# A two-layer attention kernel: stacks cleared elsewhere, keys transposed per pair of batches, values projected once per key

## The chip, the cores and the metric

One Trainium2 chip, one core. The metric is the device time of one execution in microseconds. TensorE is PE in the profile, VectorE DVE, ScalarE ACT, GpSimd POOL, SyncE SP.

## The reference

Sixteen batches of 256 tokens with 128 channels, each with a context of 64 tokens, go through two layers.

```python
# layer 0, 16 heads of 8
xn = rmsnorm(x); q = xn @ Wq; k, v = ctx @ Wkv
linear = q_phi @ (k_phi^T v) / (q_phi @ sum(k_phi))      # Taylor features of q @ Wqf, k @ Wkf
k_win, v_win = xn @ Wwin                                  # token t sees t-64 .. t
window = softmax(q @ k_win^T / sqrt(8), masked) @ v_win
x = x + concat(linear, window) @ Wout
# layer 1, 16 heads of 64, over the 64 context tokens
q, k, v = rope(x @ W1q), rope(ctx @ W1k), ctx @ W1v
x = layernorm(x + softmax(q @ k^T / 8 + mask) @ v @ Wo)
```

## The kernel before, in words

**Stages.** A batch goes through four stages: L (load and norm), A (first layer's projections, split into three bf16 parts that are written to DRAM and read back as stacks), B (first layer's attention, window and linear), C (second layer). Step s works on batch s in L, s-1 in A, s-2 in B and s-3 in C, so there are 19 steps. Batches lie in buffers of two parities. Second-layer keys and values are projected for a pair of batches at once, items P.k0, P.k1 (keys, with the rotation on VectorE and GpSimd) and P.v0 to P.v3, in even steps. What is done with them for one batch is K: K.kT (transposed keys) and K.vo (values moved by DMA).

**Order.** The work of a step is a list of items written out by hand, one list each for steps 1, 2, 3, 16, 17, 18, one for the other even and one for the other odd steps. Every engine runs through the same list and issues its own part of each item, in that order; SyncE issues all DMAs the same way. So an item can hold only what follows on the same engine. An item that TensorE fills takes the next of eight PSUM banks (the ring, 512 fp32 columns each); TensorE waits until the bank's last user has drained it. `name:j` means half j of the tokens (for A, L, P, K a plain index).

**The start.** Step 0 loads weights (SP, L382), the first batch is loaded before them. In step 1 the first batch goes through A. After the items of step 1 come the preparations of step 1: `prepare_values` (TensorE L508 and L516, ScalarE L721 and L724) makes the product of the second layer's Wv and Wo out of `ka` and `kb`; it needs `consts` 6, given by VectorE's cast of `window` (L1027). VectorE's `split_values` (L1026 on) casts `ident_b` and `window`, clears the stacks of parity 0 (`clear`, L845 to L848: qst, kst, qlin, klin), subtracts for the value weights (L1031), clears those of parity 1 and splits the weights of the second layer's q and k (L839). GpSimd clears its own buffers (L1056) and makes the rests of these splits (L1104). The reads of the stacks (A.rd, L450 to L464) wait for `stacks_cleared`. kst is cleared to -1, the others to 0; qst is issued as 2048 32-bit elements per partition, kst as 4096 of bf16.

**A.** A.xT transposes the batch (L537, L538); VectorE makes xnT and its two parts xnU, xnL (L881 to L888). A.qk is q and k_win (L494 to L496, used by every three-product group), ScalarE rounds hi (L746) and mid (L749), VectorE rest (L895) and lo (L899). A.enc is the linear attention's key side (L569, L570), with ehi, erest (L911), emid, elo (L919) in the same way, and in the first batch also its weights. A.w0, A.w1, A.w2 write the parts to DRAM (L387).

**First layer's values, A.vw.** A query block of 64 tokens sees 128 keys, its own 64 and the 64 before, so four overlapping windows of 128 tokens lie in a batch. xnT has 64 zero columns in front, and TensorE projects each window (L552), four products of 128 x 128 x 128 fp32, so most tokens are projected twice. ScalarE copies the bank into vw in one instruction (L752). VectorE is not in this item.

**Second layer's keys, K.kT.** For one batch TensorE transposes its 64 rows of `ka` in eight pieces (L593 as a product, L595), and ScalarE writes the bank twice into kbd, each time with one head of a pair zeroed by `sel` (L770). VectorE makes the mask row in this item (L937). B.s and B.t are window scores (L603 to L629), B.pv their output (L639), C.s the second layer's scores with kbd (L690, L692), C.y its output (L707), C.p transposes of probabilities (L699).

## Time and profile before

| | us |
|---|---|
| median of three runs (lowest, highest) | 617.72 (617.53, 619.55) |
| the profiled execution | 618.72 |
| its span, first to last instruction | 616.9 |
| TensorE / VectorE / ScalarE / GpSimd busy | 555.6 / 487.4 / 374.1 / 307.3 |

Every row below is of the one profiled execution. A matmul's recorded length includes its way through the array, so the pitch from one to the next is shorter; the chain of waits gives pitches. fp32 products and loads appear as two records each, fp32 transposes as one.

### The profile page before, as it was taken

The page shows a single profiled execution, that of the slowest core. Times are in us where ns is not written, and L with a number is a line of the kernel's source. Part 1 is how long each engine was busy: PE and PEld are TensorE (multiplying, and loading weights), DVE is VectorE, ACT ScalarE, POOL GpSimd, SP SyncE. Part 2 cuts the span into 40 slices and gives each one's busy share as a digit, 9 for nine tenths or more (in the row PEclk, how much of TensorE's full clock was granted, in tenths as well). Part 3 has the DMA queues.
Part 4 walks back from the last instruction along what each step waited for, and adds up shares of the span by engine and source line. Part 5 has one row for each costly group of instructions (what it writes and reads, how often), then busy time and mean ns, then how long its engine had stood idle before and what let it go on. Part 6 is the DMA issues. An engine that isn't in the chain of part 4 may idle for free.

```text
span 616.9 us, 17370 instructions
## 1 busy us (share of the span) xinstructions
PE 555.6 (90%) x6493; PEld 467.9 (76%) x6493; DVE 487.4 (79%) x1152; ACT 374.1 (61%) x793; POOL 307.3 (50%) x337
## 2 busy tenths in 40 slices
PE   2618899999999999999999999999999999999764
PEld 2516668888887888788887888788888888787653
DVE  2696387889889897989788988989698988877663
ACT  1303586576848594858667584859476775858421
POOL 2120264647456573747364655657374746465313
PEclk9999899999999999999999999999999999999956
DMA  6391928484585649283938459474929285661000
GB/s 206 98 111 54 125 72 120 91 137 76 103 131 93 79 115 143 82 104 85 134 89 124 70 104 137 82 87 118 138 78 113 56 135 89 105 98 41 10 0 11
DMA packets 151129, 59.28 MB, mean 96 GB/s; under 512 B 83334, under 2 KB 148614, under 8 KB 151046
## 3 DMA queue, kind: packets, MB, share of 16 engines
q1 hardware_dynamic: 151046, 58.17, 56.6%
q8 instruction: 53, 0.87, 0.7%
q14 instruction: 30, 0.25, 0.2%
...
## 4 chain that ended last, share of the span: by engine, by line
PE 67%; DVE 20%; issue 5%; POOL 2%; ACT 2%; DMA 1%; SPq 1%; DVEq 0%; POOLq 0%; ACTq 0%
PE ring L707 9%; PE ring L692 7%; PE ring L639 5%; PE ring L699 5%; DVE mx L943 5%; PE ring L625 4%; PE ring L629 3%; PE ring L494 3%; PE ring L666 3%; PE ring L496 3%; PE ring L495 3%; PE ring L603 2%; PE ring L606 2%; DVE qT L976 2%; PE ring L647 2%
## 5 line engine op out<-in xcount | busy, mean ns | idle before, releaser
L1088 POOL TENSOR_TENSOR pex<-pex,rsum 128x512 f32<-128x512 f32 x64 | 66.5, 1042 | 132.7 <-DVE rsum L1006 132.7
L820 ACT COPY qs<-ring 64x512 f32<-64x512 f32 x128 | 74.2, 580 | 50.6 <-PE ring L496 46.4
L1080 POOL TENSOR_TENSOR qs<-qs,sinT 128x512 f32<-128x512 f32 x60 | 76.9, 1281 | 23.3 <-ACT qs L820 23.3
L1083 POOL TENSOR_TENSOR qT<-qT,qs 128x512 f32<-128x512 f32 x60 | 76.9, 1282 | 13.1 <-DVE qT L976 5.5
L943 DVE TENSOR_REDUCE mx<-ring 128x4 f32<-128x512 f32 x128 | 80.5, 674 | 1.0 <-PE ring L606 1.0
L692 PEld LDWEIGHTS ring<-kbd,qT 128*128 128x128 f32 x512 | 69.9, 198 | 2.4
L796 ACT ACTIVATE pt<-ring 128x512 f32<-128x512 f32 x128 | 69.0, 599 | 4.0 <-PE ring L629 3.1
L692 PE MATMUL ring<-kbd,qT 128*128 128x128 f32 x512 | 70.0, 281 | 0.0
L707 PE MATMUL ring<-vo,pT 128*128 128x128 f32 x512 | 64.9, 281 | 0.8 <-ACT pT L829 0.8
L707 PEld LDWEIGHTS ring<-vo,pT 128*128 128x128 f32 x512 | 61.3, 196 | 1.5 <-issue 1.0
L825 ACT ACTIVATE pex<-pex 128x512 f32<-128x512 f32 x64 | 40.5, 633 | 30.1 <-DVE pex L996 30.0
L989 DVE TENSOR_REDUCE mx<-ring 128x8 f32<-128x512 f32 x64 | 43.6, 681 | 14.0 <-PE ring L692 13.8
L829 ACT COPY pT<-ring 128x512 f32<-128x512 f32 x64 | 37.0, 590 | 27.8 <-PE ring L699 27.4
L606 PEld LDWEIGHTS ring<-kst,qst 112*128 112x128 bf16 x512 | 39.7, 97 | 15.7 <-issue 0.2
L629 PEld LDWEIGHTS ring<-qst,kst 114*128 114x128 bf16 x512 | 39.5, 97 | 15.7
L625 PE MATMUL ring<-ident_b,window 128*128 128x512 bf16 x128 | 48.9, 382 | 1.7 <-DMA qst<-feat 1.6
L606 PE MATMUL ring<-kst,qst 112*128 112x128 bf16 x512 | 49.6, 218 | 0.0
L629 PE MATMUL ring<-qst,kst 114*128 114x128 bf16 x512 | 49.5, 218 | 0.0
L603 PE MATMUL ring<-window,ident_b 128*128 128x512 bf16 x128 | 49.3, 385 | 0.0
L1003 DVE TENSOR_REDUCE lsum<-pex 128x8 f32<-128x512 f32 x64 | 43.3, 677 | 5.0 <-ACT pex L825 4.1
L699 PE MATMUL ring<-ident,pex 128*128 128x128 f32 x256 | 38.6, 278 | 8.9 <-POOL pex L1088 8.3
L976 DVE TENSOR_TENSOR qT<-ring,cosT 128x512 f32<-128x512 f32 x64 | 43.1, 681 | 3.6 <-ACT qs L820 3.2
...
## 6 DMA issues: line engine op xcount, KB each, us to landing
...
```

The costliest lines, as they stand in the source:

```text
L606: last = mm(r[:, 128 * k:128 * k + 128], qst[p][0:KS, h, j, :, :].rearrange("r e t -> r (e t)"), kst[p][0:KS, h, 128 * j:128 * j + 128], s ...
L625: mm(r, window[:, j, 0, :], ident_b[:, :].rearrange("k (a t) -> k a t", a=1).broadcast_to([128, 4, 128]), start=True, stop=False)
L629: last = mm(r[:, 128 * k:128 * k + 128], kst[p][0:KT, h, 128 * j:128 * j + 128], qst[p][0:KT, h, j, :, :].rearrange("r e t -> r (e t)"), s ...
L692: last = mm(r[:, 128 * k:128 * k + 128], qT[:, 4 * i + k, 128 * j:128 * j + 128], kbd[p][:, 4 * i + k, :], start=False, stop=k == 3)
L699: last = tr(r[:, 128 * k:128 * k + 128], pex[:, i, 128 * k:128 * k + 128], ident[:, :])
L707: last = mm(r[:, 0:128], pT[:, k // 4, k % 4, :], vo[p][:, k, :], start=k == 0, stop=k == PAIRS - 1)
L796: nc.scalar.activation(pt[:, j, 4 * g:4 * g + 4, :].rearrange("r h t -> r (h t)"), r, ACT.Exp, scale=float(HD0) ** -0.5).then_inc(ring_dra ...
L820: last = cp(qs[64 * e:64 * e + 64, n % 2, :], r[64 - 64 * e:128 - 64 * e, :])
L943: v.tensor_reduce(out=mx[:, j, 4 * g:4 * g + 4], in_=r.rearrange("t (h r) -> t h r", r=128), axis=AX.X, op=ALU.max).then_inc(ring_drained[ ...
L1080: g.tensor_tensor(out=part, in0=part, in1=sin, op=ALU.mult).then_inc(c_qp, 1)
L1083: g.tensor_tensor(out=qT[:, 2 * n:2 * n + 2, :], in0=qT[:, 2 * n:2 * n + 2, :], in1=part, op=ALU.add).then_inc(c_qr, 1)
L1088: g.tensor_tensor(out=pex[:, i, :].rearrange("t (h s) -> t h s", s=S), in0=pex[:, i, :].rearrange("t (h s) -> t h s", s=S), in1=rs, op=ALU ...
```

## The change

- `clear` on VectorE is divided: `clear_q` (qst) and `clear_k` (kst, qlin, klin). Parity 0 is cleared as VectorE's first work, parity 1 inside A.enc of step 1, qst before and the rest after the block product. kst is filled through a 32-bit view, 2048 elements that each hold -1 twice. The casts of `ident_b` and `window` move from `split_values` into A.enc of step 1.
- K.kT goes. P.t0 and P.t1 transpose the keys of both batches (128 rows) in four pieces each, and ScalarE writes kbd of both parities, two parities by two heads, four activations of 128 x 256 for each item. K.m keeps the mask row.
- A.vw projects each token once (two products), and five ScalarE copies place the results in vw. xnT loses its zero columns, and GpSimd one memset for each parity.
- All order lists are new. In step 1, q and k come before the encoder block and L.load after A.w2.

```diff
-CLEARED = (9, 17)
+CLEARED = (8, 15)
...
     1: items("""
-        A.xT:0 A.enc:0 A.vw:0 A.emid:0 A.elo:0 A.qk:0 A.rest:0 A.mid:0 L.load:0 A.w0:0 A.lo:0 A.w1:0 A.w2:0
+        A.xT:0 A.qk:0 A.rest:0 A.mid:0 A.enc:0 A.w0:0 A.lo:0 A.emid:0 A.elo:0 A.w1:0 A.vw:0 A.w2:0 L.load:0
         L.norm:0 A.load:0 A.rd:0"""),
     2: items("""
-        A.xT:0 A.load:0 A.qk:0 A.vw:0 A.rest:0 A.enc:0 P.v0:1 B.s0:0 B.s1:0 A.mid:0 B.s2:0 B.s3:0 B.s0:1
-        A.emid:0 A.w1:0 A.w0:0 P.v1:1 B.s1:1 B.s2:1 B.lin0:0 B.s3:1 B.m:0 A.lo:0 A.elo:0 A.w2:0 B.lin1:0
-        B.lin2:0 B.lin3:0 B.m:1 P.k0:0 P.k1:0 L.load:0 B.lpv:0 B.t0:0 B.t1:0 B.t2:0 B.t3:0 B.t0:1 B.t1:1
-        B.t2:1 B.t3:1 B.pv:0 B.o:0 B.norm:0 L.norm:1 B.pv:1 B.cT:0 B.o:1 A.rd:0 P.v2:1 B.norm:1 B.op:0
-        B.cT:1 P.v3:1 B.op:1 B.xT:0 B.xT:1 K.vo:1 K.kT:1"""),
+        A.xT:0 A.load:0 A.qk:0 A.rest:0 A.enc:0 P.v0:1 B.s0:0 B.s1:0 A.w0:0 A.emid:0 A.mid:0 B.s2:0 A.vw:0
+        B.s3:0 B.s0:1 B.s1:1 B.m:0 A.elo:0 B.s2:1 B.lin0:0 B.lin1:0 B.s3:1 A.w1:0 A.lo:0 A.w2:0 P.v1:1
+        B.lin2:0 P.k0:0 L.load:0 B.m:1 B.lin3:0 B.t0:0 B.t1:0 P.k1:0 B.t2:0 B.t3:0 A.rd:0 B.lpv:0 B.pv:0
+        B.t0:1 B.t1:1 B.t2:1 B.o:0 B.t3:1 K.m:1 B.norm:0 L.norm:1 P.v2:1 P.v3:1 B.pv:1 B.cT:0 P.t0:0
+        B.o:1 K.vo:1 B.norm:1 B.op:0 B.cT:1 B.xT:0 B.op:1 P.t1:0 B.xT:1"""),
     3: items("""
-        A.xT:0 L.load:0 C.q0:0 C.q1:0 K.kT:1 B.s0:0 B.s1:0 B.s2:0 B.s3:0 B.s0:1 B.s1:1 C.q2:0 A.enc:0
-        A.qk:0 B.m:0 A.rest:0 B.lin0:0 A.w0:0 C.q3:0 B.s2:1 A.emid:0 B.s3:1 B.lin1:0 B.lin2:0 A.mid:0 C.s0:0
-        B.lin3:0 B.t0:0 C.d0:0 B.m:1 B.t1:0 C.e0:0 A.lo:0 A.elo:0 C.n0:0 B.lpv:0 C.s1:0 B.t2:0 C.d1:0
...
     "even": items("""
...
+        B.s0:0 B.s1:0 B.s2:0 B.s3:0 C.q0:0 A.xT:0 B.s0:1 B.s1:1 C.q1:0 K.m:1 B.m:0 B.lin0:0 B.s2:1
+        C.q2:0 A.qk:0 A.rest:0 P.v0:1 A.enc:0 B.lin1:0 B.lin2:0 A.load:0 B.s3:1 A.w0:0 C.q3:0 A.mid:0 A.lo:0
+        L.load:0 A.vw:0 C.s0:0 B.m:1 B.t0:0 B.t1:0 C.d0:0 A.emid:0 B.t2:0 B.t3:0 P.k0:0 C.e0:0 C.n0:0
+        P.v1:1 P.v2:1 A.w1:0 C.s1:0 C.d1:0 B.lin3:0 B.t0:1 A.elo:0 B.t1:1 A.w2:0 C.e1:0 A.rd:0 C.n1:0
+        L.norm:1 B.t2:1 B.lpv:0 B.pv:0 C.p0:0 B.t3:1 C.s0:1 C.d0:1 B.o:0 B.norm:0 C.p1:0 C.s1:1 C.d1:1
+        C.e0:1 C.n0:1 B.pv:1 B.cT:0 B.o:1 C.e1:1 C.n1:1 B.norm:1 C.y:0 B.op:0 P.k1:0 C.p0:1 B.cT:1
+        C.p1:1 P.t0:0 B.xT:0 B.op:1 C.fin:0 C.y:1 P.v3:1 K.vo:1 B.xT:1 P.t1:0 C.fin:1"""),
...
     "odd": items("""
...
+        L.load:0 A.xT:0 B.s0:0 C.q0:0 B.s1:0 C.q1:0 A.vw:0 B.s2:0 B.s3:0 B.s0:1 B.s1:1 B.lin0:0 C.q2:0
+        A.qk:0 K.vo:1 A.rest:0 B.m:0 B.lin1:0 B.s2:1 B.lin2:0 B.lin3:0 B.s3:1 C.q3:0 A.enc:0 A.w0:0 B.m:1
+        C.s0:0 A.mid:0 C.d0:0 A.emid:0 B.t0:0 B.t1:0 B.t2:0 A.elo:0 A.lo:0 C.e0:0 B.lpv:0 C.n0:0 B.t3:0
+        C.s1:0 C.d1:0 L.norm:1 B.t0:1 A.w1:0 B.pv:0 C.e1:0 C.n1:0 B.t1:1 B.t2:1 B.o:0 B.norm:0 B.t3:1
+        C.p0:0 C.s0:1 C.d0:1 B.cT:0 C.p1:0 C.s1:1 C.e0:1 C.d1:1 B.pv:1 C.e1:1 C.n0:1 A.w2:0 C.n1:1
+        B.op:0 B.o:1 B.norm:1 A.rd:0 C.y:0 C.fin:0 B.xT:0 K.m:1 A.load:0 C.p0:1 B.cT:1 C.p1:1 B.op:1
         C.y:1 B.xT:1 C.fin:1"""),
...
@@ -289,7 +289,7 @@
         junk = sb("junk", [128, D])
         ssq, ms, rstd0 = sb("ssq", [128, NJ]), sb("ms", [128, NJ]), sb("rstd0", [128, NJ])
         xs = sb("xs", [128, NJ, D])
-        xnT = two("xnT", [D, W + T])
+        xnT = two("xnT", [D, T])
         ctxT = two("ctxT", [D, 2, S])
         xnU, xnL = sb("xnU", [D, T]), sb("xnL", [D, T])
         ctxU, ctxL = sb("ctxU", [D, 2, S]), sb("ctxL", [D, 2, S])
@@ -548,8 +548,8 @@
                         if b.h == 0:
                             pe.wait_ge(cleared, CLEARED[p])
                         pe.wait_ge(a_xnT, b.at(1, 1))
-                        for n in range(4):
-                            last = mm(r[:, 128 * n:128 * n + 128], xnT[p][:, W * n:W * n + 128], wwin_s[:, D:2 * D],
+                        for n in range(NJ):
+                            last = mm(r[:, 128 * n:128 * n + 128], xnT[p][:, 128 * n:128 * n + 128], wwin_s[:, D:2 * D],
                                       start=True, stop=True)
                         last.then_inc(ring_filled[bank], 1)
                     if name == "A.enc":
@@ -585,14 +585,11 @@
                             drained(pe, ring_drained, st, "A.xT", 0, own=bank)
                         mm3(r, ctxU[:, :, :].rearrange("c a s -> c (a s)"), ctxL[:, :, :].rearrange("c a s -> c (a s)"),
                             wvo_r[:, 0, n, :], wvo_r[:, 1, n, :]).then_inc(ring_filled[bank], 1)
-                    if name == "K.kT":
-                        pe.wait_ge(k_kr, b.same(2, 2))
-
-
-                        rows = slice(S * p, S * p + S)
-                        mm(r[:, 0:S], ka[rows, 0, 0:128], ident[rows, rows], start=True, stop=True)
-                        for k in range(1, PAIRS):
-                            last = tr(r[:, S * k:S * k + S], ka[rows, k // 4, 128 * (k % 4):128 * (k % 4) + 128], ident[rows, rows])
+                    if name in ("P.t0", "P.t1"):
+                        i = int(name[-1])
+                        pe.wait_ge(k_kr, b.same(2, i + 1))
+                        for k in range(4):
+                            last = tr(r[:, 128 * k:128 * k + 128], ka[:, i, 128 * k:128 * k + 128], ident[:, :])
                         last.then_inc(ring_filled[bank], 1)
 
 
@@ -749,9 +746,18 @@
                         cp(mid[:, QK], rest[:, :]).then_inc(a_mid, 1)
                     if name == "A.vw":
                         act.wait_ge(ring_filled[bank], fill)
-                        last = cp(vw[p][:, 0:NJ * 2 * PAIRS * 3 * VC].rearrange("r (x c) -> r x c", c=3 * VC)[:, :, 0:3 * VC]
-                                  .rearrange("r x (o c) -> r x o c", c=VC)[:, :, 0:3:2, 0:HD0],
-                                  r.rearrange("r (x o d) -> r x o d", o=2, d=HD0))
+                        to = vw[p][:, 0:NJ * 2 * PAIRS * 3 * VC].rearrange("r (x c) -> r x c", c=3 * VC).rearrange("r x (o c) -> r x o c", c=VC)
+
+                        def place(at, j, e, rows):
+                            x = (2 * j + e) * PAIRS
+                            return cp(to[at, x:x + PAIRS, 0:3:2, 0:HD0],
+                                      r[rows, 128 * (j if at.start or e else j - 1):][:, 0:128].rearrange("r (x o d) -> r x o d", o=2, d=HD0))
+
+                        for k in range(NJ):
+                            place(slice(0, 128), k, 1, slice(0, 128))
+                            last = place(slice(64, 128), k, 0, slice(0, 64))
+                            if k:
+                                last = place(slice(0, 64), k, 0, slice(64, 128))
                         last.then_inc(ring_drained[bank], 1)
                     if name == "A.enc":
                         if b.first:
@@ -764,10 +770,12 @@
                     if name == "A.emid":
                         act.wait_ge(a_erest, b.at(1, 1))
                         cp(mid[:, EN], erest[:, :]).then_inc(a_emid, 1)
-                    if name == "K.kT":
+                    if name in ("P.t0", "P.t1"):
+                        i = int(name[-1])
                         act.wait_ge(ring_filled[bank], fill)
-                        for e in range(2):
-                            last = nc.scalar.activation(kbd[p][:, :, S * e:S * e + S], r.rearrange("d (k s) -> d k s", s=S), ACT.Identity,
+                        for q, e in itertools.product(range(2), range(2)):
+                            last = nc.scalar.activation(kbd[q][:, 4 * i:4 * i + 4, S * e:S * e + S],
+                                                        r.rearrange("d (k b s) -> d b k s", b=2, s=S)[:, q, :, :], ACT.Identity,
                                                         scale=sel[:, e:e + 1])
                         last.then_inc(ring_drained[bank], 1)
                     if name in ("P.v0", "P.v1", "P.v2", "P.v3"):
@@ -841,11 +849,18 @@
             v.memset(minus_half[:, :], -0.5).then_inc(consts, 1)
             v.memset(ones_col[:, :], 1.0).then_inc(consts, 1)
 
-            def clear(p):
+            def clear_q(p):
                 v.memset(qst[p][:, :, :, :, :], 0.0).then_inc(stacks_cleared, 1)
-                v.memset(kst[p][:, :, :], -1.0).then_inc(stacks_cleared, 1)
+
+            def clear_k(p):
+
+                twice = float(np.array([0xBF80BF80], np.uint32).view(np.float32)[0])
+                v.memset(kst[p][:, :, :].rearrange("r h t -> r (h t)").bitcast(F32), twice).then_inc(stacks_cleared, 1)
                 v.memset(qlin[p][:, :, :], 0.0).then_inc(stacks_cleared, 1)
                 v.memset(klin[p][:, :, :], 0.0).then_inc(stacks_cleared, 1)
+
+            clear_q(0)
+            clear_k(0)
 
             def split_first(st):
                 dve.wait_ge(loaded[0], n_loaded[0])
@@ -878,14 +893,14 @@
                             v.tensor_scalar(xs[:, k, :], xa[p][:, k, :], rstd0[:, k:k + 1], None, ALU.mult).then_inc(a_xs, 1)
                     if name == "A.xT":
                         dve.wait_ge(ring_filled[bank], fill)
-                        v.tensor_scalar(xnT[p][:, W:W + T], r[:, 0:T], nw_s[:, :], None, ALU.mult).then_inc(a_xnU, 1)
+                        v.tensor_scalar(xnT[p][:, :], r[:, 0:T], nw_s[:, :], None, ALU.mult).then_inc(a_xnU, 1)
                         upper(ctxU[:, p, :], r[:, T:T + S]).then_inc(a_ctxU, 1)
                         dve.wait_ge(a_xnU, b.at(2, 1))
-                        upper(xnU[:, :], xnT[p][:, W:W + T]).then_inc(a_xnU, 1)
+                        upper(xnU[:, :], xnT[p][:, :]).then_inc(a_xnU, 1)
                         dve.wait_ge(a_ctxU, b.at(1, 1))
                         v.tensor_tensor(out=ctxL[:, p, :].bitcast(F32R), in0=r[:, T:T + S], in1=ctxU[:, p, :], op=ALU.subtract)
                         dve.wait_ge(a_xnU, b.at(2, 2))
-                        v.tensor_tensor(out=xnL[:, :].bitcast(F32R), in0=xnT[p][:, W:W + T], in1=xnU[:, :], op=ALU.subtract).then_inc(a_xnT, 1)
+                        v.tensor_tensor(out=xnL[:, :].bitcast(F32R), in0=xnT[p][:, :], in1=xnU[:, :], op=ALU.subtract).then_inc(a_xnT, 1)
                         last = v.tensor_copy(ctxT[p][:, :, :], r[:, T:T + S].rearrange("c (a s) -> c a s", a=1).broadcast_to([D, 2, S]))
                         last.then_inc(ring_drained[bank], 1)
                     if name == "A.rest":
@@ -904,8 +919,10 @@
                             v.memset(ones3[0:3, :], 1.0).then_inc(consts, 1)
                             v.tensor_copy(qfT[:, 1:H0, :], qfT[:, 0:1, :].broadcast_to([FD, H0 - 1, HD0])).then_inc(consts, 1)
                             v.tensor_copy(kfT[:, 1:H0, :], kfT[:, 0:1, :].broadcast_to([FD, H0 - 1, HD0])).then_inc(consts, 1)
+                            clear_q(1)
                             dve.wait_ge(prep_pe, 1)
                             v.tensor_tensor(out=bd[:, :], in0=r[:, 0:128], in1=blocks[:, :], op=ALU.mult).then_inc(prep_ev, 1)
+                            clear_k(1)
                         dve.wait_ge(a_ehi, b.at(1, 1))
                         wait(dve, a_elo, b.at(1, 0))
                         v.tensor_tensor(out=erest[:, :], in0=r[:, 0:S], in1=hi[:, EN], op=ALU.subtract).then_inc(a_erest, 1)
@@ -914,6 +931,9 @@
                             src = r[q, S:S + D].rearrange("s (k e d) -> s k e d", e=2, d=HD0)
                             last = v.tensor_copy(vbd[p][q, :, 9 * e:9 * e + HD0], src[:, :, e, :])
                         last.then_inc(ring_drained[bank], 1)
+                        if b.first:
+                            v.tensor_copy(ident_b[:, :], ident[:, :])
+                            v.tensor_copy(window[:, :, 0, :], window_f[:, :, :]).then_inc(consts, 1)
                     if name == "A.elo":
                         dve.wait_ge(a_emid, b.at(1, 1))
                         v.tensor_tensor(out=lo[:, EN], in0=erest[:, :], in1=mid[:, EN], op=ALU.subtract).then_inc(a_elo, 1)
@@ -932,7 +952,7 @@
                         one = "s (a d) -> s a d"
                         rope(ka[:, i, :], kb[:, i, :], r, coskm[:, :].rearrange(one, a=1),
                              sinkm[:, :].rearrange(one, a=1), ring_drained[bank])
-                    if name == "K.kT":
+                    if name == "K.m":
                         dve.wait_ge(in_m[p], b.same(32, 32))
                         v.tensor_scalar(mrow[p][0:3, :], mrow_u[p][:, :], -1.0, big3[:, :], ALU.add, ALU.mult).then_inc(k_mrow, 1)
 
@@ -1023,14 +1043,10 @@
                         v.tensor_scalar(zn[:, :], z[:, :], mv[:, 0:1], rstd1[:, :], ALU.subtract, ALU.mult).then_inc(c_zn, 1)
 
             def split_values(st):
-                v.tensor_copy(ident_b[:, :], ident[:, :])
-                v.tensor_copy(window[:, :, 0, :], window_f[:, :, :]).then_inc(consts, 1)
-                clear(0)
                 for n in range(4):
                     dve.wait_ge(prep_ev, 6 + n)
                     v.tensor_tensor(out=wvo_r[:, 1, n, :].bitcast(F32R), in0=ring[:, 2 + n, :], in1=wvo_r[:, 0, n, :],
                                     op=ALU.subtract).then_inc(w_rest, 1)
-                clear(1)
                 dve.wait_ge(loaded[3], n_loaded[3])
                 for part, src in ((w1k_r, qs[:, :, :].rearrange("c a n -> c (a n)")), (w1q_r, qT[:, 0:4, :].rearrange("c k t -> c (k t)"))):
                     upper(part[:, 0, :], src).then_inc(w_upper, 1)
@@ -1049,7 +1065,7 @@
 
             def clear(p):
                 n = 1 if p == 0 else CLEARED[0]
-                for part, value in ((mrow[p][:, :], 0.0), (xnT[p][:, 0:W], 0.0), (vw[p][:, :], 0.0),
+                for part, value in ((mrow[p][:, :], 0.0), (vw[p][:, :], 0.0),
                                     (values(p)[:, :, HD0:VC], 1.0), (values(p)[:, :, 2 * VC + HD0:3 * VC], 1.0), (vbd[p][:, :, :], 0.0),
                                     (vbd[p][0:64, :, HD0:HD0 + 1], 1.0), (vbd[p][64:128, :, 2 * HD0 + 1:2 * HD0 + 2], 1.0)):
                     wait(pool, cleared, n)
```

## Rows read from the trace of the kernel before

**Rows 1.** The page: busy time of each engine, share of the span, instructions.
```profile
PE 555.6 (90%) x6493; PEld 467.9 (76%) x6493; DVE 487.4 (79%) x1152; ACT 374.1 (61%) x793; POOL 307.3 (50%) x337
```

**Rows 2.** Windows: busy time (count) of PE, PEld, DVE, ACT, POOL; PEclk, DMA, GB/s.
```profile
34.00:48.00 14.00, 1.00 (x4) 0.48 (x4) 12.80 (x12) 0.00 (x0) 4.99 (x2) 1.00 1.06 108
222.50:289.38 66.88, 66.05 (x809) 56.09 (x808) 57.93 (x141) 45.99 (x98) 38.30 (x41) 1.00 0.60 105
550.00:588.00 38.00, 32.54 (x394) 27.26 (x394) 28.61 (x61) 23.98 (x47) 18.55 (x20) 0.97 0.16 35
```

**Rows 3.** The chain of waits in order of time, 289 to 358: start, us, what.
```profile
289.38 0.89 PE ring L552 x8
...
341.92 0.87 PE ring L699 x8
...
345.95 0.36 PE ring L593 x2
346.31 0.43 PE ring L595 x7
```

**Rows 4.** Who waited for whom, TensorE: us in total, times, longest.
```profile
PE ring L494 <- DVE xnL L888: 13.0, 1, 13.0
```

**Rows 5.** VectorE in order of time, 0 to 60: start, us, instruction.
```profile
6.04 0.17 DVE L875 TENSOR_SCALAR ms<-ssq 128x2 f32<-128x2 f32 x1 [5.15 <-ACT junk L739]
...
9.58 0.41 DVE L888 TENSOR_TENSOR xnL<-xnT,xnU 128x256 fp32r<-128x256 f32 x1
...
15.30 0.23 DVE L911 TENSOR_TENSOR erest<-ring,hi 128x64 f32<-128x64 f32 x1 [3.02 <-ACT hi L763]
...
18.66 0.69 DVE L895 TENSOR_TENSOR rest<-ring,hi 128x512 f32<-128x512 f32 x1 [0.90 <-ACT hi L746]
...
34.17 1.76 DVE L845 MEMSET qst<- 128x2048 uint32 x1 [0.38 <-issue]
36.73 3.47 DVE L846 MEMSET kst<- 128x4096 bf16 x1 [0.80 <-issue]
...
41.74 0.63 DVE L839 CAST w1k_r<-qs 128x1024 fp32r<-128x1024 f32 x1
...
45.37 2.42 DVE L888 TENSOR_TENSOR xnL<-xnT,xnU 128x256 fp32r<-128x256 f32 x1
```

**Rows 6.** The chain of waits, 44 to 92: start, us, what.
```profile
49.49 1.71 PE ring L552 x8
```

**Rows 7.** Groups by line and shape: busy us, mean ns, idle before.
```profile
L770 ACT ACTIVATE kbd<-ring,sel 128x512 f32<-128x512 f32 x32 | 20.2, 683 | 18.6 <-PE ring L595 18.1
...
L806 ACT ACTIVATE lT<-ring,eps_col 128x256 f32<-128x256 f32 x32 | 13.4, 476 | 2.3 <-PE ring L647 2.3
...
L739 ACT ACTIVATE junk<-xa 128x128 f32<-128x128 f32 x32 | 10.1, 317 | 0.5
...
L752 ACT COPY vw<-ring 128x512 f32<-128x512 f32 x16 | 9.7, 607 | 5.8 <-PE ring L552 5.5
...
L759 ACT COPY wt<-ring 128x128 f32<-128x128 f32 x1 | 0.3, 265 | 6.3 <-DVE wt L908 6.3
```

**Rows 8.** ScalarE in order of time, 308 to 350.
```profile
318.20 1.17 ACT L820 COPY qs<-ring 64x512 f32<-64x512 f32 x2 [0.54 <-PE ring L496]
```

**Rows 9.** All engines in order of time, 0 to 60.
```profile
14.61 0.43 SPq L424 DMA_DIRECT2D xa<-in_x  x1
...
16.38 0.56 PE L494 MATMUL ring<-xnU,wq_r 128*128 128x256 f32 x1
...
20.97 0.97 SPq L387 DMA_DIRECT2D stack<-lo  x2
...
24.45 0.58 ACT L721 COPY pex<-ring 128x512 f32<-128x512 f32 x1 [3.71 <-PE ring L508]
...
42.51 2.65 POOL L1104 TENSOR_TENSOR w1k_r<-qs,w1k_r 128x1024 fp32r<-128x1024 f32 x1 [18.27 <-DVE w1k_r L839]
```

**Rows 10.** DMA issues: count, KB each, median us from issue to landing.
```profile
xa<-in_x SPq DMA_DIRECT2D x16, 128.0 KB, 3.3
```

52 lines of the change are left out of this document (21 added, 31 removed), and 2 rows, old and new, of the table RINGED.

## The prediction

> **What bounds the kernel now.** I read the page's busy shares first: TensorE is busy for 90% of the span, VectorE for 79%, ScalarE 61%, GpSimd 50% [rows 1]. A share says nothing of stages, so next the windows [rows 2]. In the steady part a pair of batches (an even and an odd step) takes 66.88 us and TensorE is busy for 66.05 of them, so about 0.8 us per pair is idle; VectorE has 57.93, ScalarE 45.99. In the start, 34 to 48 us, it is the other way round: TensorE 1.0 us, VectorE 12.8. In 550 to 588, the last step that still has the first layer, TensorE has 32.54 of 38 us, so about 5.5 us there are waits. Third, the chain of waits in order of time: over a steady pair nearly every piece is a TensorE instruction behind the one before it, so there an instruction taken off TensorE shortens the pair by its pitch, not by its recorded length. The pitches I need are in [rows 3]. Last, who waited: TensorE's one long wait is 13.0 us, for VectorE's xnL of the second batch [rows 4]. Its cause is in VectorE's order of time [rows 5]: the clearing of the second set of stacks runs from 34.17 to 41.74 us, and only then come the weight splits and that batch's xnT, xnU, xnL.
>
> **The change, part by part.**
>
> *First layer's values.* Per batch eight TensorE records (four fp32 products of two passes) become four. The eight have a pitch sum of 0.89 us [rows 3], so 0.445 goes per batch. Batches 2 to 15 lie in steps 3 to 16, all in the full stretch: 14 x 0.445 = 6.2 us. For batch 0 I count nothing: its products move behind other work and nobody waits for them. For batch 1 the group took 1.71 us, at half pace, straight after the long wait [rows 6]; it now has half the columns and stands about 3 us of work later, so between 0.45 and 0.86 remain, and I count 1.0 gone.
> The price is on ScalarE: one copy of 0.607 us becomes five copies of 128 columns or half the partitions, 0.265 each [rows 7]. 5 x 0.265 = 1.33, so 0.72 more per batch. Whether they overlap decides: two copies of 64 partitions each take 1.17 us together [rows 8], which is two full lengths, and these five change partitions too, so I take no overlap. The Trainium skill (ScalarE: Activation LUTs, on what ACT_TABLE_LOAD and ACTIVATE cost) says that ACTIVATEs in a row overlap by about 93 ns. By it the five would hold the engine for 0.95 us and the price would be 0.35.
>
> *Second layer's keys.* Before, each batch has two pieces of 0.36 and 0.43, so 0.79 us [rows 3]. After, a pair has eight full transposes; eight of the same kind take 0.87 [rows 3]. Of the 16 old groups one lies in step 17, among waits, and is worth nothing. 15 x 0.79 - 8 x 0.87 = 4.9 us, of which I keep 4.8. On ScalarE four activations of 0.683 per pair become eight of 256 columns; the nearest row is an activation of that size, 0.476 [rows 7]. 8 x 0.476 - 4 x 0.683 = 1.08 us more. With the copies ScalarE has 45.99 + 1.08 + 1.44 = 48.5 us per pair of some 65.3, so it stays covered; the activations stand beside the last output products of a step and the next step's first score products, and the first user of the keys comes a third of a step later. The mask row stays one VectorE instruction, only moved. K.vo's two DMAs move too, but stay behind the copy they wait for.
>
> *The stacks.* VectorE's clear of one set takes 7.57 us from its first start to the next work (34.17 to 41.74), and kst's 4096 elements are 3.47 of it [rows 5]. As 2048 elements it should be half, 1.74, so a set takes 5.84. The first set now runs from 0.9 to about 6.7 us, where VectorE was idle until 6.04: the first batch is 0.7 late. The second set runs inside step 1. If that were all, 7.57 us would go, for the 13.0 us wait would lose the whole block.
> But something else moves, and this is the step in which I choose. L.load of step 1 (the second batch's x and context) was SP's first item after the weights, at 14.61 us. It now stands behind A.w2, which waits for both lo tiles. ScalarE's L.norm waits for that load, and in ScalarE's queue the copies of the value preparation stand behind L.norm; before, the first ran at 24.45 [rows 9]. I walk the new step 1. xnL ends at 9.99 + 0.7 = 10.7. The q and k block took from 16.38 to the end of rest at 19.35 [rows 5, 9]: 2.97, so 13.6. Then the encoder block: VectorE's small feature copies 0.5 (an estimate), qst's clear (2.56 from its start to kst's start [rows 5]), the block product 0.3: 17.0. The rest of the clear, 5.84 - 2.56 = 3.3, ends at 20.3, and erest comes then (before at 15.30 [rows 5]). vbd, the two casts, lo and elo are about 2.1 (an estimate: lo is of rest's size, 0.69, the others are smaller): 22.4. A.w2's two issues take 0.97 [rows 9]: 23.4. The load lands 3.3 us after its issue [rows 10]: 26.7, context a little later, 27.0. Two squares of 0.317 [rows 7] with their accumulator reads, about 1.0: 28.0. So the copy at 24.45 comes at about 27.9, 3.45 late, and the chain behind it (the value products, the splits, the second batch's transposes) is as before. Net gain 7.57 - 3.45 = 4.1 us. Bounds: 7.6 if the load does not hold the copies, and nothing if the second clear (0.8 us pauses included) is as slow as before and w2 is held up again. I take the walk, since every link of it has a row.
> What is late next: xnL took 2.42 us while GpSimd split weights, against 0.41 alone [rows 5, 9]. GpSimd starts that on VectorE's casts as before, so the slowness stays. The stack reads (A.rd) of the first batch waited for the clearing too; they come earlier and their users later, so nothing there.
>
> *The order lists.* Every list is new. Walking the new even and odd lists with eight ring banks and the pitches of each engine, I find TensorE held only for tenths of a microsecond, as now, so I count 0.8 us of idle per pair as before. Step 18 keeps the order on each engine; step 17 is rearranged, and I leave its 5.5 us of waits as they are.
>
> **Sum.** 6.2 + 1.0 + 4.8 + 4.1 = 16.1 us. The profiled execution took 618.72 us (span 616.9), so it would come to 602.6; the median of the runs, 617.72, is 1.0 below it and comes to 601.6, rounded to 601.5.
>
> **The rivals.**
> 1. *The start keeps the whole clear.* The load of the second batch lands before ScalarE gets there, or the clears run faster than their old pauses suggest. 7.6 instead of 4.1: about 598; with a little idle of the steady part gone as well, 593 to 598. For it: the link from erest to A.w2 in my walk is partly an estimate. Against: the queue order above.
> 2. *The cover is thinner than it looks.* VectorE has 57.93 of 66.88 us per pair [rows 2] and runs without a pause through the first 18 us of an even step; with TensorE 1.6 us shorter VectorE is 89% busy, and half of the steady saving may come back as waits for its drained banks: 11.0 / 2 = 5.5 back, and some of the start's gain with it, 607 to 610.
> 3. *Slower than before.* Place: ScalarE in the first third of each step. The five value copies stand in front of B.m:1's copy, which releases the shift DMA, and of the exponentials that free ring banks; the keys' activations stand in front of the query copies from which GpSimd's two 1.3 us operations follow. TensorE then stops on a full ring. Seven pairs would each have to lose 16.1 / 7 = 2.3 us more than now to be level; at 3.2 us per pair, every extra ScalarE microsecond and a shift DMA exposed, 16.1 is overdone by 6.3: 624. Against it: ScalarE is idle for 21 us per pair now, and the extra is 2.5.
> 4. *It does not do what it says:* the VectorE block only moves, since the same chain of step 1 is lengthened by as much as step 2 loses. Then the start gives 0 and the products alone 12.0: 605.7.
>
> **How the numbers follow.** Forecast 0.50; rival 1 0.20; rival 4 0.08; rival 2 0.15; rival 3 0.05; and 0.02 that the effects cancel to within 0.3% (1.9 us, about what a measurement of this kernel can tell from no change). Everything but the last two is faster: 0.93; same 0.02; slower 0.05. The range goes from 592 (rival 1 with its bonus) to 610 (rival 2); outside lie rival 3, the cancelling case and the tails of rivals 1 and 2, together under 0.2.
>
> **What would show it.** Right: value products of four records at 0.45 us per batch in the chain; eight transposes in 0.87 per pair; a steady pair of 65.2 to 65.5 us with TensorE idle under 1 us; kst's clear near 1.75 us; TensorE's wait for xnL down from 13.0 to between 8 and 10 at the same place while the value preparation starts 3 us later; ScalarE at about 48.5 us per pair. Wrong: a pair above 66 us with waits of TensorE for ScalarE or VectorE; the preparation copy still at 24 us (rival 1); ScalarE's five copies far from 1.33 us; a shift DMA wait in front of L625 in every step (rival 3).

## The result and the profile after

The kernel after took 614.72 us (median of 11 runs, 612.03 to 617.17), the kernel before beside it 619.55 (11 runs). The ratio is 0.9919, 95% interval [0.9891, 0.9948]: faster by 5 us, where 16 were forecast, and outside the range.

The page of the kernel after, busy time of each engine (as in [rows 1]):

```profile
PE 544.4 (89%) x6349; PEld 461.6 (75%) x6349; DVE 476.8 (78%) x1152; ACT 392.4 (64%) x889; POOL 309.6 (50%) x335
```

TensorE has 11.2 us less to do, as planned, and the span fell by 2.4 (616.9 to 614.5). The windows of three steady pairs (columns as in [rows 2]), and then of two stretches within the second:

```profile
196.95:267.03 70.08, 65.85 (x790) 56.41 (x790) 57.01 (x141) 48.12 (x111) 38.57 (x40) 0.98 0.64 101
267.03:336.21 69.18, 65.75 (x790) 56.14 (x790) 57.03 (x141) 48.20 (x111) 38.56 (x40) 0.98 0.66 103
336.21:404.64 68.43, 64.69 (x791) 55.06 (x790) 57.25 (x141) 48.30 (x111) 38.77 (x40) 1.00 0.61 101
310.00:314.10 4.10, 2.00 (x19) 1.63 (x17) 4.10 (x9) 3.16 (x6) 3.42 (x3) 1.00 0.01 4
315.30:318.90 3.60, 3.60 (x19) 2.82 (x18) 3.35 (x10) 2.47 (x5) 2.84 (x3) 0.53 0.03 6
```

A pair takes 68.4 to 70.1 us, not the 65.3 forecast and not the 66.88 of before. TensorE idles for 3.4 to 4.2 of them. Who waited, TensorE (as in [rows 4]):

```profile
PE ring L494 <- DVE ctxT L904: 11.3, 6, 2.1
PE ring L537 <- DVE xs L893: 8.3, 1, 8.3
PE ring L494 <- DVE xnL L903: 6.5, 2, 5.0
```

The first row is new. One of its six waits, with VectorE and GpSimd in order of time:

```profile
310.60 0.47 DVE L896 TENSOR_SCALAR xnT<-ring,nw_s 128x256 f32<-128x256 f32 x1
...
311.01 1.28 POOL L1099 TENSOR_TENSOR qT<-qT,qs 128x512 f32<-128x512 f32 x1
...
311.12 1.32 DVE L847 CAST xnU<-xnT 128x256 fp32r<-128x256 f32 x1
...
312.25 1.31 POOL L1096 TENSOR_TENSOR qs<-qs,sinT 128x512 f32<-128x512 f32 x1
...
312.50 1.34 DVE L903 TENSOR_TENSOR xnL<-xnT,xnU 128x256 fp32r<-128x256 f32 x1
313.77 0.28 DVE L904 COPY ctxT<-ring 128x128 f32<-128x128 f32 x1
...
314.10 0.39 PE L494 MATMUL ring<-xnU,wq_r 128*128 128x256 f32 x1 [2.10 <-DVE ctxT L904]
```

VectorE's xnU and xnL take 0.28 and 0.58 us in the steady odd steps. Here they start just behind a GpSimd operation, and each is recorded until just after that operation ends (312.29 and 313.56). The new even list puts A.xT behind C.q0, and so these two beside GpSimd's query rotation. TensorE stands for 2.10 us, and runs at a granted clock of 0.53 (the 1.2 GHz level) from 315.3 to 318.9, 3.60 busy us. The same wait of 2.10 or 2.11 ends at 175.50, 245.43, 314.10, 383.82 and 451.71. Behind four of the five the clock falls like this for 3.4 us; behind the one at 383.82 it stays at 1.00:

```profile
451.80:455.20 3.40, 3.40 (x13) 3.11 (x14) 3.40 (x8) 1.13 (x2) 1.67 (x2) 0.50 0.01 1
383.80:387.40 3.60, 3.58 (x28) 3.21 (x29) 3.60 (x8) 2.46 (x5) 1.76 (x2) 1.00 0.01 1
```

The start went better than forecast. VectorE in the first 7 us, and TensorE's first product of the second batch (as in [rows 4, 5]):

```profile
3.42 1.76 DVE L858 MEMSET kst<- 128x2048 f32 x1 [0.38 <-issue]
...
6.72 0.10 DVE L890 TENSOR_SCALAR ms<-ssq 128x2 f32<-128x2 f32 x1
```

```profile
41.36 0.58 PE L494 MATMUL ring<-xnU,wq_r 128*128 128x256 f32 x1 [5.02 <-DVE xnL L903]
```

It stands at 41.36, before at 47.84. The second layer's first output product starts at 90.39, before at 100.84. So the first part of the run gained 10.5 us, and the rest (516.1 before, 524.1 after) lost 8.1.

### The profile page after: what moved, and what is told of

It is laid out like the page before. It is cut to its first block, busy times and chain, and to the rows that moved or that the text cites. A ratio compares the mean times of both kernels' runs of the same rounds, so it can differ in the third digit from the quotient of the medians.

```text
span 614.5 us, 17180 instructions
## 1 busy us (share of the span) xinstructions
PE 544.4 (89%) x6349; PEld 461.6 (75%) x6349; DVE 476.8 (78%) x1152; ACT 392.4 (64%) x889; POOL 309.6 (50%) x335
## 4 chain that ended last, share of the span: by engine, by line
PE 63%; DVE 15%; issue 8%; ACT 7%; DMA 3%; POOL 2%; SPq 1%; DVEq 0%; POOLq 0%; ACTq 0%
PE ring L704 9%; PE ring L689 7%; PE ring L636 5%; PE ring L696 4%; PE ring L622 4%; PE ring L626 4%; PE ring L494 4%; PE ring L496 3%; PE ring L495 3%; DMA qst<-feat 3%; PE ring L663 3%; DVE mx L963 3%; ACT qs L828 3%; PE ring L644 2%; PE ring L687 2%
## 5 line engine op out<-in xcount | busy, mean ns | idle before, releaser
L1096 POOL TENSOR_TENSOR qs<-qs,sinT 128x512 f32<-128x512 f32 x60 | 78.3, 1305 | 27.1 <-ACT qs L828 27.1
L804 ACT ACTIVATE pt<-ring 128x512 f32<-128x512 f32 x128 | 70.3, 592 | 5.2 <-PE ring L626 5.0
L996 DVE TENSOR_TENSOR qT<-ring,cosT 128x512 f32<-128x512 f32 x64 | 43.7, 684 | 16.1 <-ACT qs L828 16.0
L626 PEld LDWEIGHTS ring<-qst,kst 114*128 114x128 bf16 x512 | 39.5, 97 | 15.7
L696 PE MATMUL ring<-ident,pex 128*128 128x128 f32 x256 | 39.9, 279 | 7.4 <-POOL pex L1104 6.4
```

The lines of the kernel that those rows point to most:

```text
L626: last = mm(r[:, 128 * k:128 * k + 128], kst[p][0:KT, h, 128 * j:128 * j + 128], qst[p][0:KT, h, j, :, :].rearrange("r e t -> r (e t)"), s ...
L696: last = tr(r[:, 128 * k:128 * k + 128], pex[:, i, 128 * k:128 * k + 128], ident[:, :])
L804: nc.scalar.activation(pt[:, j, 4 * g:4 * g + 4, :].rearrange("r h t -> r (h t)"), r, ACT.Exp, scale=float(HD0) ** -0.5).then_inc(ring_dra ...
L1096: g.tensor_tensor(out=part, in0=part, in1=sin, op=ALU.mult).then_inc(c_qp, 1)
```

## The experiments

All were timed in five rounds; the kernel before stood at 619.06 to 620.25 beside them. "To even" is the steady stretch from an odd step's first output product to that of the following even step, "to odd" the other one; a pair is both. Between kernels with the new and with the old lists only the pair compares. Each figure is the length that recurs in the one profiled execution; single stretches are longer, in e6 one to odd by 4.1 us. Not all ran on the same chip, so the ratio to the kernel before beside them is the better comparison.

| kernel | median (runs) | ratio, 95% | to even + to odd |
|---|---|---|---|
| before | 619.55 (11) | 1 | 33.97 + 32.92 |
| after | 614.72 (11) | 0.9919 [0.9891, 0.9948] | 68.4 to 70.1 |
| e2: xnU, xnL from PSUM | 598.98 (6) | 0.9655 [0.9623, 0.9686] | 65.5 to 66.3 |
| e1: A.xT first | 609.07 (6) | 0.9816 [0.9784, 0.9848] | 66.8 to 67.8 |
| e7: e2, old lists in steps 1 to 3 | 595.63 (6) | 0.9600 [0.9569, 0.9631] | 65.5 to 66.0, one 67.2 |
| e11: e7, A.rest later | 596.60 (6) | 0.9631 [0.9596, 0.9666] | 66.0 to 66.5, one 67.1 |
| e3: before + clears | 609.12 (6) | 0.9824 [0.9793, 0.9855] | 33.98 + 32.93 |
| e5: e3 + values | 607.03 (5) | 0.9776 [0.9745, 0.9807] | 33.96 + 33.30 |
| e6: e3 + keys | 619.73 (12) | 0.9969 [0.9937, 1.0002] | 33.98 + 34.14 |
| e4: e3 + values + keys | 615.67 (11) | 0.9939 [0.9912, 0.9967] | 33.98 + 34.14 |
| e8: e4, PSUM | 611.58 (5) | 0.9854 [0.9823, 0.9884] | 34.04 + 34.13 |
| e9: e6, keys apart | 620.65 (12) | 1.0016 [0.9991, 1.0042] | 33.96 + 34.10 |
| e10: e5, mask row late | 606.18 (4) | 0.9787 [0.9748, 0.9826] | 33.96 + 33.30 |
| e13: e3, elo and lo late | 603.03 (6) | 0.9744 [0.9715, 0.9772] | 33.26 + 32.92 |
| e12: e5, elo and lo late | 610.24 (6) | 0.9860 [0.9831, 0.9890] | 34.06 + 33.30 |
| e14: e12, PSUM | 607.00 (6) | 0.9818 [0.9787, 0.9849] | 34.14 + 33.30 |
| e15: e12, value copies later | 614.05 (7) | 0.9912 [0.9874, 0.9950] | 34.41 + 33.30 |
| e16: e15, PSUM | 610.93 (6) | 0.9875 [0.9839, 0.9911] | 34.46 + 33.31 |

**Is it the neighbour or the place?** e2 leaves every instruction where it is and changes where two of them read. The wait of xnU for xnT, which it no longer reads, goes with it:

```
-                        dve.wait_ge(a_xnU, b.at(2, 1))
-                        upper(xnU[:, :], xnT[p][:, :]).then_inc(a_xnU, 1)
+                        v.tensor_scalar(xnU[:, :].bitcast(F32R), r[:, 0:T], nw_s[:, :], None, ALU.mult).then_inc(a_xnU, 1)
...
-                        v.tensor_tensor(out=xnL[:, :].bitcast(F32R), in0=xnT[p][:, :], in1=xnU[:, :], op=ALU.subtract).then_inc(a_xnT, 1)
+                        v.scalar_tensor_tensor(out=xnL[:, :].bitcast(F32R), in0=r[:, 0:T], scalar=nw_s[:, :], in1=xnU[:, :],
+                                               op0=ALU.mult, op1=ALU.subtract).then_inc(a_xnT, 1)
```

> The changed kernel, with xnU and xnL computed from the PSUM bank instead of from xnT in SBUF; list and positions as changed. Theory (contention): in the even steps xnU and xnL take 1.32 and 1.34 us instead of 0.28 and 0.41 because GpSimd's two query operations run beside them, TensorE waits 2.1 us for the bank and then runs 3.6 us at half clock. Then with PSUM as source xnU and xnL fall to about 0.4 to 0.6 us each, the 2.1 us wait and the half-clock stretch go, and six even steps of 3 to 3.8 us give 18 to 23 us: 593 to 598. Also the start's slow xnU and xnL (1.90, 2.42 us) go, 3 us more. Rival (queue position): A.xT's work stands behind five VectorE instructions and would be late anyway; then xnU and xnL stay long or the wait stays above 1 us, and the time stays within 612 to 616.

e1 moves A.xT:0 to the head of the even list and leaves the code.

> The changed kernel with A.xT back at the head of the even list, nothing else. Theory: xnU and xnL are over before GpSimd starts on the queries, so the wait of TensorE in the even steps (2.1 us) and the half-clock stretch go; 596 to 602. Rival (queue position) expects the same of this run, it only gives the size: if the pair stays above 68 us, neither is the cause.

Groups by line of the kernel after (busy us, mean ns, idle before), then the same two of e2:

```profile
L903 DVE TENSOR_TENSOR xnL<-xnT,xnU 128x256 fp32r<-128x256 f32 x16 | 15.6, 974 | 0.0
L847 DVE CAST xnU<-xnT 128x256 fp32r<-128x256 f32 x16 | 11.4, 713 | 0.0
```

```profile
L898 DVE TENSOR_SCALAR xnU<-ring,nw_s 128x256 fp32r<-128x256 f32 x16 | 7.6, 475 | 0.0
L902 DVE SCALAR_TENSOR_TENSOR xnL<-ring,nw_s,xnU 128x256 fp32r<-128x256 f32 x16 | 7.6, 475 | 0.0
```

With the PSUM source xnU takes 472 to 477 ns all 16 times, also at 299.96, beside GpSimd's qT add (299.85, 1.28 us). The wait for ctxT falls from 2.1 to 0.37 there, the pair to 66, the whole to 599.0: 15.7 us from two source operands. That settles the contention. Some of it lies in the start, where the second batch's xnU and xnL fall from 1.90 and 2.42 us to 0.48 each: the second layer's first output product stands at 86.77 instead of 90.39. The rest is the even steps. The five steady stretches to even are 32.8 to 33.2 us long, in the kernel after 35.4 to 37.2, while those to odd stay (32.6 to 33.5 against 32.6 to 33.1). The shortest pair of e2:

```profile
123.92:189.37 65.45, 64.11 (x791) 55.05 (x789) 55.09 (x140) 47.95 (x111) 38.73 (x40) 1.00 0.69 109
```

That is the 65.3 of the forecast. e1 takes the two away from GpSimd and gains 5.6 us, where 13 to 19 were expected: TensorE then waits 12.1 us for VectorE's m (14 waits, up to 1.4). The likely reason is that A.xT's six VectorE instructions now stand ahead of the reductions; no run tests it.

**Which part pays, under the old lists?** e3 is the kernel before with the two clear functions, the casts and CLEARED of the change. e4 adds the values and keys (K.kT:1 becomes P.t0:0 P.t1:0 K.m:1 in the even steps, 2 and 16, K.m:1 elsewhere); e5 and e6 add only one of them to e3.

> The kernel before with the stacks cleared early alone (and the two casts moved), old lists. The load of the second batch keeps its early place. Theory: nearly the whole clear of 7.6 us goes, less about 1 for the later first batch: ratio 0.988 to 0.991, TensorE's second-batch product at 40 to 42 us instead of 47.84. Rival: step 1 only gets longer by as much: within 2 us of before.

> All three code parts of the change with the order lists of before (the transposes of the keys at the places of the old ones, so P.t0 and P.t1 at the end of the even steps). Theory: the loss lies in the new lists, so this run shows what the prediction summed, 12 us from the products and 4 to 7 from the clears: 599 to 603, pair 65.3 us. Rival (cover too thin on ScalarE, whatever the list): pair at 67 us or above and 610 or more.

> The kernel before with the early clears and the first layer's values projected once a key, everything else old, the old order lists. The clears alone gave 609.1 us and a steady pair of 67.2. Theory (the values are a plain gain of TensorE; what ate the gain under the old lists is the keys' activations): 7 x 0.89 + 1 = 5 to 7 us less than the clears alone, 602 to 605, a pair of 66.2 to 66.6. Rival (ScalarE's five value copies hold up what stands behind them, B.m:1's copies and the exponentials): no gain over 609, a pair at or above 67.2 and TensorE waits for VectorE's m or for the ring.

> The kernel before with the early clears and the second layer's keys transposed for a pair of batches at once, the values old, the old order lists. Theory (the eight key activations in front of C.q0's query copies in ScalarE's queue give back more than the products save): 612 to 617, that is 3 to 8 us above the clears alone (609.1), with TensorE waits for VectorE's m late in the odd steps. Rival (the keys are a plain gain of 0.7 us a pair and the values are what loses): 603 to 606.

The clears alone are worth 11 us, where 7.6 was the upper bound of the prediction: the second batch's first product stands at 36.73 instead of 47.84, 11.1 earlier. The block of clears accounts for 7.95 of them (33.79 to 41.74, from the last value split to the weight splits). The other 3.1 come from a wait in front of it. TensorE's first product of the value preparation, in before and in e3:

```profile
23.33 1.94 PE L508 MATMUL ring<-ident,ka 128*128 128x128 f32 x8 [5.32 <-DVE window L1027]
20.54 1.07 PE L508 MATMUL ring<-ident,ka 128*128 128x128 f32 x8 [1.49 <-DVE rest L902]
```

The cast of `window` that releases it stood behind the second batch's norm on VectorE (22.29 us) and stands at 17.93 in e3, and the whole preparation comes 3.1 us earlier (its last split ends at 30.65, before at 33.79).

By the medians the values then take off 2 us (the two ratios' intervals overlap) and the keys cost 10.6. The values gain nothing in the steady part, where the pair of e5 is 0.35 longer than that of e3. The keys' loss is 1.2 us in each steady stretch to odd; the rest lies in the start (the second layer's first output product at 91.26, in e3 at 88.16) and in single long stretches, and is not explained. One profiled start says little to 3 us: e5, e10, e12 and e15 have the same code and lists up to there and stand at 85.85, 87.16, 87.06 and 89.03. Windows of e3 (first two) and e5 (last two), to odd and to even:

```profile
124.81:157.74 32.93, 32.93 (x412) 28.27 (x410) 28.74 (x70) 23.86 (x52) 19.07 (x20) 1.00 0.55 94
157.74:191.72 33.98, 33.06 (x399) 27.77 (x398) 29.21 (x72) 22.19 (x49) 19.32 (x21) 1.00 0.74 116
```

```profile
122.86:156.16 33.30, 32.55 (x408) 27.87 (x407) 28.43 (x70) 24.56 (x56) 19.03 (x20) 1.00 0.58 98
156.16:190.12 33.96, 32.91 (x395) 27.22 (x394) 29.19 (x72) 23.04 (x53) 19.30 (x21) 1.00 0.74 115
```

TensorE does four records less in each stretch, and neither gets shorter. To even the recurring length is 33.96 to 34.04 in before, e3, e4, e5, e6, e8, e9 and e10, whatever TensorE has to do. Something else sets it, and the trace of before names it. The chain of waits there, 243 to 262 us, pieces of one even step:

```profile
243.53 0.30 DVE z L1010
...
247.72 0.99 DVE mx L943 x2
...
250.11 0.91 DVE mx L943 x2
...
253.91 1.03 DVE mx L943 x2
...
255.11 1.24 DVE lo L919
...
258.46 1.03 DVE lo L899
259.49 0.61 DVE lsum L1003
...
260.40 1.05 POOL pex L1088
```

From z of the last output product to the pex multiply (16.87 us from start to start) every piece is VectorE, with 0.55 of GpSimd in it. TensorE runs beside that chain with 0.84 idle per pair, all of it here.

**Is that chain the bound?** e13 takes elo and lo out of it in the even steps; TensorE's order is as before.

```
- B.s3:1 A.w0:0 A.elo:0 B.lin0:0 ... B.m:1 A.lo:0 A.w2:0 B.lin2:0 C.e0:0 C.n0:0
+ B.s3:1 A.w0:0 B.lin0:0 ... B.m:1 B.lin2:0 C.e0:0 C.n0:0 A.elo:0 A.lo:0 A.w2:0
```

> The clears alone (609.1 us, a pair of 67.2) with the same move of elo, lo and A.w2 in the even steps. Theory (VectorE's chain): the stretch before the even step's first output product falls from 33.98 to 33.1 to 33.5, where TensorE takes over with 33.06 busy, a pair of 66.3 to 66.7, 603 to 606, and the difference to the same kernel with the values becomes 0.4 to 0.5 a pair in that stretch, where it was 0.02. Rival: 609, and the values still worth nothing there.

> The clears and the values under the old lists (607.0 us, a pair of 67.3), with VectorE's elo (1.24 us here, 0.28 where GpSimd rests) and lo (1.10) of the even steps moved behind C.n0's sum, and A.w2 with them. TensorE's order is untouched. Theory (in the first 18 us of an even step, from z of the last output product to the pex multiply of GpSimd, the chain runs over VectorE alone, in the kernel before too, so no TensorE work saved there counts): the chain is 1.2 to 1.8 us shorter, the stretch from an odd step's first output product to the even step's falls from 33.96 to 32.9 to 33.3, a pair of 66.2 to 66.6, 600 to 603. Rival (TensorE and its ring set that stretch, as the prediction had it): 33.96 stays, 606 to 608.

e13 did what the theory said: z to multiply 15.43 instead of 16.87, to even 33.26, a pair of 66.18, 6 us in all. The two moved operations also got shorter, for in the chain they had stood beside GpSimd's query operations: elo 0.24 instead of 1.24 us, lo 0.68 instead of 1.10. e12 makes the same move with the values in. 600 to 603 us were expected, and it lost 3 us. ScalarE there, and in e13, from the query copies to the exponential that the multiply needs:

```profile
446.75 1.17 ACT L829 COPY qs<-ring 64x512 f32<-64x512 f32 x2
447.95 1.38 ACT L756 COPY vw<-ring 128x128 f32<-128x128 f32 x5
...
451.19 0.61 ACT L834 ACTIVATE pex<-pex 128x512 f32<-128x512 f32 x1
```

```profile
372.35 1.17 ACT L820 COPY qs<-ring 64x512 f32<-64x512 f32 x2
373.55 0.61 ACT L752 COPY vw<-ring 128x512 f32<-128x512 f32 x1
...
375.91 0.63 ACT L825 ACTIVATE pex<-pex 128x512 f32<-128x512 f32 x1
```

From the copies to the exponential it is 4.44 us with the five copies and 3.56 with one, and z to multiply is 16.28 against 15.43. So once VectorE's chain is shorter, the values' price on ScalarE lies on the path. The rest of the stretch pays as well: from the multiply to the next output product it is 11.5 us in e12 and e13, 10.8 in e5 and e3, since the moved work now stands there. So e13 gains 1.4 and gives back 0.7, and e12 gains 0.6 and gives back 0.7. That makes 34.06 against 33.96, some 0.6 us in six even steps; the rest of e12's loss of 3 is not explained. e15 moves the five copies behind C.e0 in ScalarE's order of the even steps, nothing else.

> The clears, the values and the late elo and lo under the old lists (610.2 us, the stretch before an even step's first output product 34.06), with ScalarE's five value copies of the even steps moved behind C.e0, so that the exponentials of wt and pex no longer stand behind them. TensorE and VectorE are untouched. Theory (the values' price is 0.8 us of ScalarE on the path to the pex multiply): the stretch falls to 32.8 to 33.1, under the 33.26 of the kernel without the values, a pair of 66.1 to 66.4 (the odd step keeps its own 0.75 of waits) and 601 to 604. Rival (the copies delay only what waits anyway, and something else makes the 34.06): 609 to 611.

The chain shortened as expected (z to multiply 15.35), but the time did not, 614 instead of 601 to 604: TensorE now waits up to 1.69 us for the bank that the copies release. This place was too late for a ring of eight banks; one between the two was not tried. e14 and e16 are e12 and e15 with PSUM sources; each is 3 us faster, as e8 is 4 us faster than e4. Their expectations (596 to 600, 598 to 601) were missed by what e12 and e15 had missed.

> The clears, the values, the late elo and lo, old lists, and xnU and xnL from PSUM: a candidate without the keys' part. Theory (the start loses the slow xnU and xnL, 3 to 4 us as under the old lists with everything in; the steady pair as without PSUM or 0.1 longer, since the two operations are 0.47 each and stand in VectorE's chain): 596 to 600. Rival (the PSUM source helps in every even step): a pair under 65.8 and 594 or less.

> The same with xnU and xnL from PSUM. Theory: 3 us less than without, all in the start, as the two kernels without the moved copies had it (610.2 and 607.0): 598 to 601. It would be the fastest without the keys' part and no faster than the new lists with PSUM and the old start (595.6).

**To odd.** e5's windows show 0.75 idle where e3 has none: TensorE waits 0.44 for m and 0.31 for wt. e10 moves one VectorE instruction, the mask row, out of the way in the odd steps.

> The clears and the values under the old lists (607.0 us, a pair of 67.3), with one VectorE instruction of the odd steps, the mask row of the second layer (0.56 us), moved from between the reductions to the place of K.vo, late in the step. TensorE's work and order are untouched. Theory (in the first third of a step VectorE has no pause, so the products of m wait for its reductions, and the values' 0.45 us comes back as that wait): the waits for m in the odd steps (0.44 each) go and a pair is 0.3 to 0.5 shorter, 66.8 to 67.0, 603 to 606. Rival (ScalarE's five value copies set the end, since they stand in front of the next exponentials): the wait moves to the next user and the pair stays at 67.3, 607.

The wait for m went and that for wt grew (0.8): the rival held, ScalarE's copies are as late as VectorE's reductions. e9 puts the pair's two transpose groups ahead of and between other work, to free ScalarE before C.q0:

> The clears and the keys under the old lists (619.7 us, a pair of 68.1 at best), with the two transpose groups at the end of an even step moved apart and ahead: the first behind the first output transposes of the second tile, the second between the two transposes of the first layer's output. Only their place changes. Theory (what costs is eight activations of ScalarE in a row in front of C.q0's query copies): half of them are then done before, VectorE's m comes 1 us earlier in each odd step, a pair of 66.7 to 67.3 and 610 to 614. Rival (the keys' activations cost wherever they stand, or the products do): 617 to 621 and a pair of 68 as before.

A miss: 620.7 us instead of 610 to 614. All activations end before the query copies, and the stretch is 34.10 still. What moved is z of the second tile. In e3 TensorE does the key pieces behind the last output product, in e9 the two groups stand in front of it (0.44 each and a wait of 0.33 for GpSimd's ka): z starts 8.77 us after the stretch's beginning (271.19 to 262.42), in e3 7.37 (337.03 to 329.66). From z to the pex multiply it is then 16.36 us, in e3 16.57. So what the earlier place saves behind z it loses in front of it. With all keys behind the output product (e6, e4) eight activations, 3.03 us, stand in front of ScalarE's query copies, and z to multiply is 17.80 in e6: 1.2 us more, to the same effect.

**The start, and the small moves.** e8 is e4 with PSUM sources. e7 is e2 with steps 1 to 3 from the old lists. e11 is e7 with A.rest:0 behind B.s3:1 in the odd list.

> All of the change's code under the old order lists (615.7 us), with xnU and xnL taken from PSUM. In the old lists xnU and xnL ran at 0.3 to 0.6 us, away from GpSimd's work, in the steady part. Theory (the PSUM source helps only where the two stand beside GpSimd's operations): the steady pair stays at 68 to 69, and only the start gains its slow xnU and xnL of the second and third batch, 2 to 4 us: 611 to 614. Rival (the source itself is what counts, or the saved wait between the two): a gain as large as in the new lists, 598 to 602.

> The kernel after with xnU and xnL taken from PSUM (599.0 us) and the order lists of steps 1, 2 and 3 of the kernel before. Theory (the new lists of the start give back what the early clears gain: the second layer's first output product stood at 88.3 us with the clears under the old lists and at 93.2 in the PSUM kernel): that product at 86 to 89 and 592 to 595 in all, the steady pair unchanged at 65.5 to 66.3. Rival (the time was only handed on, and the steps behind wait for it): no change, 598 to 600, and a third step that is longer by what the second saved.

> The new steady lists with xnU and xnL from PSUM and the old lists of the start (595.6 us, a pair of 65.9), with one VectorE instruction of the odd steps, A.rest (0.69 us), moved from ahead of the last two reductions to behind them. TensorE's order is untouched. Theory (VectorE sets when the products of m start): their wait of 0.67 in an odd step falls under 0.2 and a pair is 0.4 to 0.6 shorter, 65.3 to 65.5, 591 to 594. Rival (the later hi, mid and lo parts delay the stacks, or the copies of C.q3 come late): no gain or a loss, 595 to 598, with TensorE waits for the ring or the shift DMA.

e8: the pair stays at 68.2, since the old lists have the two away from GpSimd in the steady part, and 4 us come from outside it. e7 has the best median, 3.4 us under e2. Its expectation rested on a misread row (93.2 was e2's second output product; the first is at 86.8, in e7 at 86.5), and the two profiled spans are equal (594.1, 594.5), so how much of the 3.4 is from the lists is open. e11: the wait of 0.67 for m went and 1.2 for the bank that A.rest releases came; no gain.

## Why the prediction was wrong, step by step

- **What bounds the kernel now: failed, for the old lists.** I wrote that over a steady pair nearly every piece of the chain is TensorE's. It is so in the odd step's 32.92 us, but in the even step 17 us of the chain lie on VectorE, in the trace of before, and I took busy shares and the pair's 0.8 idle for proof. All the TensorE time priced at its pitch in those stretches was worth nothing as long as that chain stood (e5, e13). It did not decide the result, for in the new lists the chain is broken: e2's stretch to even is 32.8 us, its pair 65.45 at best where I had 65.3, and in the chain of waits from 156.56 to 189.37 only 4.5 us are VectorE's and 25 TensorE's. With the two contended operations mended, pairs of 65.45 to 66.31 came out, so most of the steady saving and in some pairs nearly all of it. Rival 2 named the place (VectorE without a pause for 18 us), but priced it at half the saving.
- **The order lists: failed, and this is the step that made the forecast miss.** I walked them with eight banks and each engine's pitches and forecast 0.8 idle per pair; it is 3.4 to 4.2. The walk used xnU and xnL at their old durations. They became 1.3 us each by their new neighbour, TensorE waited 2.1 us in every even step and lost its full clock behind most of these waits, and e2 gives 15.7 us back. Some 3.4 of these (1.90 + 2.42 us against 0.48 each) are the start's own slow xnU and xnL, which the kernel before had too and the forecast kept. The row that warned of it was in my own text: xnL at 2.42 beside GpSimd [rows 5], which I held to be a matter of the start. The Trainium skill (SBUF — State Buffer, Who interferes with whom) says that an operation of VectorE with two inputs in SBUF contends with a GpSimd operation that reads SBUF, that in the fast modes of a copy or cast whoever issues first holds the shared port pair for the whole instruction, and that one with at most one SBUF input outside those modes does not contend. The trace agrees: 311.12 to 312.44 against GpSimd's end at 312.29, and 0.47 with the PSUM source.
- **Values.** Sizes right: four records in 0.44 us, five copies in 1.38 (1.33 forecast), no overlap. The estimate of 0.95 from the 93 ns of the Trainium skill (ScalarE: Activation LUTs, What ACT_TABLE_LOAD costs) does not hold for these copies. Four of the keys' activations, of 0.47 or 0.48 us each, do take 1.57 together, so they overlap by 0.11. What failed under the old lists is 6.2 us gained and nothing lost: there it is 0.
- **Keys.** Eight transposes in 0.88, ScalarE 48.2 per pair (48.5 forecast), both right. That the activations stay covered failed under the old lists: 1.2 us in every odd step (e6).
- **Stacks.** Clears of 1.76 us, ms at 6.7, the load behind A.w2, all as walked; the preparation copy at 26.30 instead of 27.9, and A.qk 6.5 earlier instead of 4.1. The two preparation copies ran in a row, so the last value split ends 1.5 us later than before (35.27 against 33.79) and not 3.45, and of the 7.95 of the clears 6.5 remain. TensorE's wait for xnL is 5.0 us, below the 8 to 10 that I named as a sign. The walk also left out that the cast of `window`, which moves with the clears, had held the preparation up: with the load at its old place that is worth another 3.1 (e3). From A.qk to 90.39 another 4.0 us were gained that I had as 1.0 at most; which part of the change brings them is open. Start in all: 10.5 against 5.1. This surplus of 5.4 is not the mechanism that I forecast, and it made up for a third of what the contention cost.
- **Sum.** 5.1 + 11.0 = 16.1 forecast; 10.5 - 8.1 = 2.4 between the profiled spans, 5.0 by the ratio of the runs. With e2's edit the part behind the start gains 8.7 (516.1 to 507.3, profiled) where 11.0 were forecast for the steady part, and the whole gains 3.4%, some 21 us, more than the 16.1 forecast because of the start.
- **Rival 3** had its place right (ScalarE ahead of the exponentials and the query copies), and e6, e12 and e15 show its mechanism under the old lists. It is not what made this kernel slow.
